# Projections of 192 features with float32 parts: contraction rows split 128 and 64, five products for six

### What does this kernel compute?

```python
def _layernorm(x, eps=1e-05): ...

def _sinkhorn_plan(scores):            # three rounds, in the log domain
    u, v = zeros, zeros
    for _ in range(3):
        u = log_mu - logsumexp(scores + u[:, None] + v[None, :], axis=-1) + u
        v = log_mu - logsumexp(scores + u[:, None] + v[None, :], axis=-2) + v
    return exp(scores + u[:, None] + v[None, :])

h = concat([cls, patches(x) @ W + b, txt])        # 64 images, 274 tokens, 192 features
n = layernorm(h)
q, k, v = heads(n @ Wq + bq), heads(n @ Wk + bk), heads(n @ Wv + bv)   # 12 heads of 16
attn = _sinkhorn_plan(q @ k.T / sqrt(16)) * 274
h = h + layernorm((attn @ v) @ Wo + bo + n) * ln_g + ln_b
W0, W1 = w_fc * C0, w_proj * C1                   # (768, 192) and (192, 768)
out = h + gelu(layernorm(h) @ W0.T + b0) @ W1.T + b1
```

### What does the change do?

The features are split into 128 and 64. The transposed tokens now lie in three slots of 128 rows: the high part of the first 128 features, their low part, and a slot that holds the high part of the last 64 features in rows 0 to 63 and their low part in rows 64 to 127. The weights of the last 64 features stand twice, one copy under the other. A triple of PRODUCTS is (part of the weights, slot of the weights, slot of the tokens), and five products, each with 128 contraction rows, take the place of six with 96; the product of low and low parts of the last 64 features is included in the fifth. The projections of queries and keys and of values change in the same way as that of the feed-forward, which is shown. The lists of calls on all engines are in a new order throughout: TensorE's spare matmuls at the start go from 49 to 43 in those lines that differ, and in two places ScalarE's row of logarithms no longer stands between gelus, so two explicit table loads go.

```diff
-HALF = E // 2
+LAST = E - P
+HALF_ROWS = (P, LAST)
-PRODUCTS = tuple((w, t, half) for w, t in ((0, 0), (1, 0), (0, 1)) for half in range(2))
+PRODUCTS = ((0, 0, 0), (0, 0, 1), (0, 1, 2), (1, 0, 0), (1, 1, 2))
...
-        wqk_part = [sb(f"wqk_{i}", [HALF, 2, BLOCKS, P], F32R) for i in ("high", "low")]
+        wqk_part = [sb(f"wqk_{i}", [P, 2, BLOCKS, P], F32R) for i in ("high", "low")]
...
-        hnT_part = [sb(f"hnT_{i}", [HALF, 2, S], F32R) for i in ("high", "low")]
+        hnT = sb("hnT", [P, 3, S], F32R)
...
-        h2T_part = [sb(f"h2T_{i}", [HALF, 2, S], F32R) for i in ("high", "low")]
+        h2T = sb("h2T", [P, 3, S], F32R)
...
-        POOL_FIRST, POOL_PREPS, VECTOR_PREPS, FFN_PREPS = 3, 32, 10, 52
+        POOL_FIRST, POOL_PREPS, VECTOR_PREPS, FFN_PREPS = 3, 33, 10, 54
...
-                    last = nc.tensor.transpose(bank[0:HALF, P * t:P * t + ROWS[t]],
-                                               src[0:ROWS[t], t, HALF * half:HALF * half + HALF],
-                                               ident[0:ROWS[t], 0:ROWS[t]])
+                    rows, ready = ROWS[t], slice(P * t, P * t + ROWS[t])
+                    if half == 0:
+                        last = nc.tensor.transpose(bank[:, ready], src[0:rows, t, 0:P],
+                                                   ident[0:rows, 0:rows])
+                        continue
+                    last = nc.tensor.transpose(bank[0:LAST, ready], src[0:rows, t, P:E],
+                                               ident[0:rows, 0:rows])
...
-                for i, (w, t, half) in enumerate(PRODUCTS):
-                    last = nc.tensor.matmul(bank[:, 0:S], w0_part[w][:, half, P * c:P * c + P],
-                                            h2T_part[t][:, half, :],
+                for i, (w, slot, t) in enumerate(PRODUCTS):
+                    last = nc.tensor.matmul(bank[:, 0:S], w0_part[w][:, slot, P * c:P * c + P],
+                                            h2T[:, t, :],
                                             start=(i == 0), stop=(i == len(PRODUCTS) - 1))
...
-            def split_high(job, image, dst, ready):
+            def split_high(job, image, half, tokens, ready):
+                rows = HALF_ROWS[half]
                 act.wait_ge(*full(job, image))
                 bank = held(job, image)
-                nc.scalar.activation(dst, bank[0:dst.shape[0], 0:S], ACT.Copy).then_inc(ready, 1)
+                nc.scalar.activation(tokens[0:rows, 2 * half, :], bank[0:rows, 0:S], ACT.Copy)\
+                    .then_inc(ready, 1)
...
-            def split_low(job, image, half, high, low, ready):
+            def split_low(job, image, half, tokens, ready):
                 dve.wait_ge(*full(job, image))
                 bank = held(job, image)
                 dve.wait_ge(ready, 2 * image + half + 1)
-                nc.vector.tensor_tensor(low, bank[0:HALF, 0:S], high.bitcast(F32), ALU.subtract)\
+                if half == 0:
+                    nc.vector.tensor_tensor(tokens[:, 1, :], bank[:, 0:S], tokens[:, 0, :].bitcast(F32),
+                                            ALU.subtract).then_inc(freed(job, image), 1)
+                    return
+                nc.vector.tensor_tensor(tokens[LAST:P, 2, :], bank[0:LAST, 0:S],
+                                        tokens[0:LAST, 2, :].bitcast(F32), ALU.subtract)\
                     .then_inc(freed(job, image), 1)
...
+                for lo in (0, LAST):
+                    rows = slice(lo, lo + EMBED_CHOICES[1] - P)
+                    scaled(pool.tensor_copy(pair_last[rows, :], pair[rows, 1, :]))
...
             gelu(4, 0)
             gelu(4, 1)
             gelu(4, 2)
-            load_exp_table()
-            a_rows(5)
             gelu(4, 3)
...
     def halves(w):
-        return w.reshape(2, HALF, -1).transpose(1, 0, 2)
+        first, last = w[0:P], w[P:E]
+        return np.stack([first, np.concatenate([last, last], axis=0)], axis=1)
```

More of the change, by code:

```diff
@@ new lines, in _ @@
+            project(1, 1, 5)
+            scores(0, FIRST, 7, 7)
+            project(1, 2, 0)
+            scores(0, FIRST, 8, 3, 1, 4, 2, 6, 7, 3, 1, 4)
+            values(1, 2, 2)
+            scores(0, FIRST, 17, 6, 7, 5, 3, 1, 4, 6, 7, 5, 3)
+            embed(2, 0, 1)
+            embed(2, 1, 4)
+            turn_logs("L", 0, 0, 6)
+            spare(8, 7)
+            scores(1, FIRST, 0, 7, 5)
+            spare(3, 3)
+            scores(0, COLUMNS, 0, 3)
+            scores(1, FIRST, 2, 1)
@@ new lines, in _ @@
+            scores(0, COLUMNS, 1, 4)
+            scores(1, FIRST, 3, 6)
+            scores(0, COLUMNS, 2, 2, 0, 7, 5)
+            values(1, 1, 3)
+            scores(0, COLUMNS, 6, 4, 2, 0, 7, 5, 3)
+            values(1, 0, 4)
+            scores(0, COLUMNS, 12, 2, 0, 4, 7, 5, 3)
+            scores(1, FIRST, 4, 2)
+            scores(0, COLUMNS, 18, 0, 4, 7, 5, 3, 0, 4, 7, 5)
+            embed(3, 0, 3)
+            turn_hn(2, 0, 0)
+            spare(3, 4)
+            turn_logs("M", 0, 1, 4)
@@ new lines, in _ @@
+            scores(1, FIRST, 5, 7, 5)
+            turn_hn(2, 1, 1)
+            scores(1, FIRST, 7, 6, 3, 2)
+            embed(3, 1, 4)
+            scores(0, PLAN, 0, 7, 5, 6)
+            scores(1, FIRST, 10, 0)
+            project(2, 0, 1)
+            scores(0, PLAN, 3, 3, 2, 7)
+            values(2, 0, 5)
+            scores(0, PLAN, 6, 6, 3, 2, 1, 4)
+            project(2, 1, 7)
+            scores(0, PLAN, 11, 6, 3)
+            project(2, 2, 2)
+            scores(0, PLAN, 13, 1)
+            scores(1, FIRST, 11, 4)
@@ L677, in _ @@
+            t4(0, 1)
+            values(2, 1, 0)
+            scores(1, FIRST, 24, 4, 5)
+            h5(0, 0, 1)
+            scores(1, FIRST, 26, 6)
             h5(0, 1)
-            values(2, 2, 1)
             h5(0, 2)
[L680 to L685, removed]
+            values(2, 2, 2)
+            turn_logs("L", 1, 0, 3)
+            t5(0, 7)
@@ L686, in _ @@
+            scores(2, FIRST, 0, 4, 5, 6, 0, 1)
+            h6(0, 0, 3)
             h6(0, 1)
+            scores(1, COLUMNS, 0, 7, 4, 5)
             h6(0, 2)
[L688 to L697, removed]
@@ new lines, in _ @@
+            out_proj(0, 0, 1)
+            scores(1, COLUMNS, 21, 2, 5, 6)
+            out_proj(0, 1, 0)
+            scores(2, FIRST, 6, 7)
+            scores(1, COLUMNS, 24, 1)
+            turn_hn(3, 0, 4)
+            scores(1, COLUMNS, 25, 3)
+            scores(2, FIRST, 7, 2)
+            scores(1, COLUMNS, 26, 5)
+            out_proj(0, 2, 6)
+            scores(2, FIRST, 8, 1)
+            embed(4, 0, 0)
+            turn_logs("M", 1, 1, 3)
+            scores(2, FIRST, 9, 5, 7)
+            turn_hn(3, 1, 2)
@@ new lines, in _ @@
+            embed(4, 1, 1)
+            scores(1, PLAN, 0, 4, 6, 3)
+            values(3, 0, 5)
+            scores(1, PLAN, 3, 2, 7)
+            project(3, 0, 4)
+            scores(1, PLAN, 5, 6, 3, 0, 2, 7, 6)
+            project(3, 1, 3)
+            scores(1, PLAN, 11, 0, 5, 2, 7)
+            project(3, 2, 4)
+            scores(1, PLAN, 15, 6, 0, 5, 2, 7, 1)
+            turn_h2(0, 0, 6)
+            scores(1, PLAN, 21, 0, 3, 5)
+            scores(2, FIRST, 11, 2)
+            h4(1, 0, 7)
@@ L738, in _ @@
+            ffn_up(0, 0, 5)
+            scores(2, FIRST, 21, 4, 3)
             t4(1, 7)
-            values(3, 1, 2)
-            scores(2, FIRST, 23, 0, 4, 3, 7)
-            h5(1, 0, 1)
+            scores(2, FIRST, 23, 2)
+            ffn_up(0, 1, 0)
+            scores(2, FIRST, 24, 1, 6, 7)
+            h5(1, 0, 4)
             h5(1, 1)
             h5(1, 2)
[L744 to L747, removed]
@@ L748, in _ @@
-            scores(3, FIRST, 1, 7)
-            ffn_up(0, 4, 1)
-            scores(3, FIRST, 2, 0)
-            ffn_up(0, 5, 6)
-            t5(1, 5)
-            scores(2, COLUMNS, 0, 2, 3, 1)
+            values(3, 2, 3)
+            turn_logs("L", 2, 0, 2)
+            ffn_up(0, 2, 1)
+            t5(1, 6)
+            scores(3, FIRST, 0, 7, 4)
+            ffn_up(0, 3, 2)
+            scores(3, FIRST, 2, 3)
+            ffn_up(0, 4, 6)
+            scores(3, FIRST, 3, 5)
+            ffn_up(0, 5, 0)
@@ new lines, in _ @@
+            scores(3, FIRST, 7, 3)
+            turn_hn(4, 0, 4)
+            turn_hn(4, 1, 2)
+            scores(3, FIRST, 8, 5)
+            embed(5, 1, 0)
+            scores(2, PLAN, 0, 6, 1, 3, 4, 2)
+            project(4, 0, 5)
+            scores(2, PLAN, 5, 6, 1, 3, 4)
+            project(4, 1, 2)
+            scores(2, PLAN, 9, 5, 6)
+            values(4, 0, 7)
+            scores(2, PLAN, 11, 1, 3, 4, 5, 0)
+            project(4, 2, 6)
+            scores(2, PLAN, 16, 1, 3, 2, 4)
@@ L893, in _ @@
-            scores(4, FIRST, 22, 6)
-            ffn_up(2, 1, 4)
-            scores(4, FIRST, 23, 1, 7, 5, 0)
-            values(5, 2, 2)
-            h5(3, 0, 6)
+            values(4, 2, 6)
+            scores(3, COLUMNS, 17, 4, 1, 3)
+            out_proj(2, 0, 2)
```

(193 more changed lines are left out.)

1511 lines of the change are left out of this document (630 added, 881 removed).

### Where does the old version spend its time?

One profiled execution on the slowest core, in us unless ns is written; L12 is line 12 of the kernel. 1 busy time (PEld: TensorE's weight loads), 2 busy tenths in 40 slices (PEclk: granted clock), 3 DMA queues, 4 the chain that ended last, 5 costly groups with the idle time before them and its releaser, 6 DMA issues.

```text
span 518.5 us, 13817 instructions; the slowest of 8 cores (510.2 to 518.5 us)
## 1 busy us (share of the span) xinstructions
PE 472.3 (91%) x4948; PEld 312.9 (60%) x4948; DVE 360.0 (69%) x1262; ACT 369.3 (71%) x1463; POOL 130.4 (25%) x208
## 2 busy tenths in 40 slices
PE   7799798997999999999999999988998999799966
PEld 7687655454657675667566666564755365446655
DVE  5449867678976998599948976798588656730430
ACT  1109688766888869887988798977997898575011
POOL 4347426972620222202500230006000100010020
PEclk9889959899999999999999999998999799989968
DMA  7653210230122002310420012201120001000000
GB/s 159 163 141 73 70 39 9 70 106 13 54 61 73 8 9 72 107 30 3 112 72 28 2 34 67 58 17 53 34 58 3 19 3 34 3 18 23 12 18 18
DMA packets 34142, 25.22 MB, mean 49 GB/s; under 512 B 6481, under 2 KB 32346, under 8 KB 34074
## 3 DMA queue, kind: packets, MB, share of 16 engines
q1 hardware_dynamic: 31786, 22.84, 16.2%
q10 hardware_dynamic: 2288, 1.50, 1.3%
HBM read 10.57 MB, written 2.81 MB: 26 GB/s over the span
## 4 chain that ended last, share of the span: by engine, by line
PE 49%; DVE 18%; ACT 12%; SPq 8%; DMA 6%; issue 4%; POOL 1%; ACTq 1%; DVEq 0%; POOLq 0%
PE bank L368 9%; PE bank L509 7%; PE bank L348 6%; SPq L306 5%; PE bank L381 5%; ACT G L1626 5%; ACT PL L1626 4%; PE bank L464 4%; PE bank L531 4%; PE bank L544 3%; DMA h_sb<-in_txt 3%; PE bank L561 2%; DVE neg_r L2001 2%; DVE neg_c L2001 2%; PE bank L486 2%
## 5 line engine op out<-in xcount | busy, mean ns | idle before, releaser
L1626 ACT ACTIVATE bank<-bank,neg_r 128x274 f32<-128x274 f32 x216 | 101.1, 477 | 29.3 <-DVE neg_r L2001 28.4
L1626 ACT ACTIVATE G<-bank,neg_c 128x274 f32<-128x274 f32 x216 | 103.0, 510 | 9.2 <-DVE neg_c L2001 7.3
L2001 DVE TENSOR_REDUCE neg_c<-bank 128x1 f32<-128x274 f32 x216 | 82.1, 431 | 20.3 <-PE bank L348 19.3
L2001 DVE TENSOR_REDUCE neg_r<-bank 128x1 f32<-128x274 f32 x216 | 84.7, 431 | 14.4 <-PE bank L348 13.5
L1626 ACT ACTIVATE PL<-bank 128x274 f32<-128x274 f32 x216 | 83.5, 444 | 13.0 <-PE bank L348 13.0
L348 PE MATMUL bank<-k_stack,q_stack 96*128 96x274 bf16 (+1 forms) x384 | 80.1, 290 | 6.5 <-DMA k_stack<-log_rest 2.4
L1482 POOL TENSOR_TENSOR rstd_b<-mv_b,minus_half 128x3 f32<-128x3 f32 x8 | 7.2, 898 | 215.2 <-DVE mv_b L2152 215.2
L348 PEld LDWEIGHTS bank<-k_stack,q_stack 96*128 96x128 bf16 (+1 forms) x384 | 31.5, 98 | 38.6 <-ACT PL L1626 11.0
L1626 ACT ACTIVATION_READ_ACCUMULATOR PL<-bank 128x1 f32 x216 | 54.6, 253 | 0.0
L1626 ACT ACTIVATION_READ_ACCUMULATOR G<-bank,neg_c 128x1 f32 x216 | 48.7, 226 | 0.0
L1626 ACT ACTIVATION_READ_ACCUMULATOR bank<-bank,neg_r 128x1 f32 x216 | 47.5, 220 | 0.0
(11 more groups left out here) (186 smaller groups left out, 932.9 us busy)
## 6 DMA issues: line engine op xcount, KB each, us to landing
x_sb<-in_x SPq DMA_DIRECT2D x7, 588.0 KB, 4.6
q_stack<-qk_parts SPq DMA_DIRECT2D x48, 72.0 KB, 2.7
k_stack<-qk_parts SPq DMA_DIRECT2D x42, 72.0 KB, 2.7
a_spread<-a_rows_dram SPq DMA_DIRECT2D x32, 68.5 KB
q_stack<-qk_parts SPq DMA_DIRECT2D x48, 36.0 KB, 2.0
out_tokens<-out_sb SPq DMA_DIRECT2D x8, 192.0 KB
k_stack<-qk_parts SPq DMA_DIRECT2D x42, 36.0 KB, 2.1
a_rows_dram<-a_row SPq DMA_DIRECT2D x8, 137.0 KB, 2.2
```

The lines of the kernel that those rows point to most:

```text
L1626: nc.scalar.activation(dst, bank[:, 0:S], ACT.Exp, accum_out=total[:, col:col + 1], **bias).then_inc(freed(job, image), 1)
L2001: nc.vector.tensor_reduce((neg_r, neg_c)[phase][:, col:col + 1], tile[:, 0:S], op=ALU.max, axis=AX_X, negate=True).then_inc(max_ready[phas ...
```

### What were the times without the change?

| | before |
|---|---|
| time, median of 3 runs | 522.19 us (521.07 to 528.81) |
| profiled execution, its own time | 520.28 us |
| span of its slowest core | 518.5 us |
| spans of the 8 cores | 510.2 to 518.5 us |
| TensorE busy | 472.3 us (91%), 4948 matmuls |
| ScalarE busy | 369.3 us (71%) |
| VectorE busy | 360.0 us (69%) |
| GpSimd busy | 130.4 us (25%) |
| chain that ended last | TensorE 49%, VectorE 18%, ScalarE 12% |

### What did the forecast say?

The prediction took TensorE to set the pace where the projections run, with ScalarE close behind. From 522.2 us it took 9 us for products and 1 us for table loads: 512 us, range 503 to 520.

### Faster or slower?

Slower: a run takes 0.72% more time than it did.

The changed kernel took 526.13 us (median of 20 runs, 521.23 to 530.09) beside 522.15 us for the kernel before (20 runs in the same session). The ratio is 1.0072, with a 95% interval of 1.005 to 1.0094: slower by 0.7%, not faster by 2%. The profiled execution of the changed kernel took 526.21 us, with spans of 511.9 to 524.5 us over the cores.

A forecast was written before the change was run, and what follows sets the result against it.

The forecast's parts named there:

- A product costs 0.13 us, and 128 rows cost no more than 96.: TensorE's projections: 0.13 us per feed-forward product, 0.15 queries and keys, 0.11 values; time per product unchanged with 128 rows.
- Three quarters of the 12 us saved on TensorE lie on the path, 9 us.: TensorE's projections: 88 products fewer save 11.6 us, plus 0.6 in the last image; 9 us of 12 shorten the time.
- The reordering is worth 1 us, for four table loads saved.: ScalarE: the new order saves four table loads of 1.28 us, 5 us; as ScalarE is second, 1 us counts.
- GpSimd's weight preparation grows by two small operations, for nothing.: GpSimd, ahead of the first feed-forward: two small operations more in weight preparation, counted as nothing.
- its other side: Reordered engines wait more for each other, TensorE's saving becomes waits: 518 to 521 us, or 526 with a poor first 150.

### Why was the prediction wrong?

**The main cause.** The kernel got slower because the new order of work costs more than the five products bring: with six products in the new order it took 1.0093 of the time before, 4.8 us more, and with five products in the old order 0.9949, 2.7 us less. The cost of the new order that could be isolated is one blocked DMA call that stands in front of an urgent one. With the load of image 5's text put behind the spread of image 1's row (the row of factors that the attention's output is multiplied by, spread over the partitions), and nothing else changed, the changed kernel went from 1.0072 of the time before to 0.9974: 5.1 us, give or take 2.5, as much as the whole loss of 0.7% (3.8 us). In the trace of core 5 SyncE's queue stands from 161.4 to 166.9 us at the text, for GpSimd; the spread lands at 176.0 us, TensorE waits 2.4 us for the context (the attention's output, multiplied by that row), and as a mean of the cores the stretch between ScalarE's two sums of logarithms of image 2 takes 30.3 us instead of 26.1. With the exchange it took 26.6 us.

**Step by step.**

- *A product costs 0.13 us, and 128 rows cost no more than 96.* Right: six took 0.76 us, five take 0.63 to 0.64 us. For queries and keys the forecast had 0.15 us, and whole groups became shorter by 0.14 (0.87 us for 1.01); for values it had 0.11, and they became shorter by 0.12.
- *Three quarters of the 12 us saved on TensorE lie on the path, 9 us.* Wrong, and the larger error. With the five products in the old order the kernel gained 0.51% (0.16 to 0.86), 2.7 us. In the profiled executions every sum of logarithms to 444 us came within 1 us of its old place. The step failed at the reading of the busy share. TensorE stood at 49.5 us in 50, but a score tile that comes alone counts about 0.29 us of busy time, while five in a row took 0.76 us in the timeline of before, 0.15 us each. So busy time held slack, and ScalarE's tiles were right behind: the chain moved onto them, with 23% of it on ScalarE where it was 12%. The chain shows the move; that the slack is what hid it is our reading.
- *The reordering is worth 1 us, for four table loads saved.* Wrong in sign. The loads were saved (ScalarE 362.5 us busy for 369.3), and the new order with six products took 1.0093 of the time before, 4.8 us more. The forecast took a change of order as neutral and looked into none of the queues. It named engines that wait more for each other as its other side, at 518 to 521 us with a poor start at 526; that last number is the one that came, though the queue's stall is at 161 us, behind the first 150.
- *GpSimd's weight preparation grows by two small operations, for nothing.* Right for the two operations: with five products in the old order the second sum of logarithms of image 1 came at 126.1 us, at 125.3 before. Wrong for what the preparation does in its new place, ahead of the first image's statistics: there VectorE stood behind GpSimd for 6.4 us (3.58 + 3.84 us for operations of 0.36 and 0.62), and the stretch that holds it, between the two sums of logarithms of image 1, took 30.8 us for 24.6. With GpSimd's work moved back behind those statistics the kernel wasn't faster (1.0132), because it then fell on three other operations of VectorE, 5.45 us for 1.06. So this is a second stall of the new order, of some 4 us in its stretch; what it costs the kernel wasn't isolated. All of the loss, 9 us, lies before 190 us, and 6 us of it are won back behind.

**What remains.** Without the queue's stall the changed kernel is level with the one before (0.9974, 0.9931 to 1.0017). The old order with five products is at 0.9949 (0.9914 to 0.9984); those two can't be told apart. In the new order the first 100 us took 2 to 4 us more (103.0 to 105.1 us for 100.7), and three profiled executions with the same calls there gave 103.0, 103.2 and 105.1; how much of it is real wasn't isolated.

**The clock.** The granted clock was lower in the new order (mean of a core 0.940, before 0.953). It wasn't shown to be a cause: with 67 more spare matmuls it was 0.951 again, and the time stayed (1.0098), and two cores at a full 1.00 from 116 to 128 us took as long for the stretch around it (30.9 and 31.5 us for 30.5); with the two DMA calls exchanged it stayed at 0.940, and the time was that of before (0.9974).

### What carries over to other kernels?

Before a reordering is called neutral, read the DMA queues in order: a transfer that waits for a slow engine must not stand ahead of one that the next product needs, and a single exchange was worth 1% here. The same holds for a long GpSimd operation: look what VectorE does beside it. A saving on an engine that shows over 95% busy is worth its cost only where the chain shows that engine in one unbroken run; where another engine is 7 us in 50 behind, test with the old order first, so that the part and the order are measured apart. To find out where a reordered kernel loses, compare landmarks that all versions share, stretch by stretch, and when a repaired stretch leaves its loss in the next one, look there for the same stall before calling it harmless: here a moved operation held up another three.

### What did the runs show of the hardware?

**Less work on TensorE brought it a lower clock.** With 264 of the products left out, the eight cores had clocks of 0.91 to 0.97 between 200 and 400 us, for 0.98 to 1.00 with all five products; TensorE was busy for 182.6 to 184.6 us of the 200 there, for 188.7 to 190.0, and on core 3 a half sum took 471 ns for 395. Of the two levels, 1.2 and 2.4 GHz, the lower one was thus granted more often. In the changed kernel the clock between 116 and 124 us was 0.59 as a mean of the cores, and TensorE had been busy for 3.4 us of the 8 from 112 to 120 us. The Trainium skill ("TensorE: Matmul & The Clock Gate", Part 1) says that the gate is set by how busy TensorE has been of late; the traces agree in direction.

**VectorE stood still beside GpSimd.** One VectorE operation on 128x192 elements took 3.58 us instead of 0.36 and ended 0.2 us after GpSimd's copy of 128x1536 elements in SBUF; on the same core it took 0.67 us once that copy was moved away. At the copy's new place, beside it and the subtraction of 3.43 us that follows, three operations of VectorE took 5.45 us instead of 1.06 and ended 0.2 us after the subtraction. In the kernel before four maxima of VectorE over a PSUM bank took 1.47 us beside the same subtraction, no longer than elsewhere. The Trainium skill ("GPSIMD Engine Reference", 1. Specifications) lists GpSimd's SBUF interfaces as shared with VectorE, with contention for VectorE instructions that have two SBUF inputs; the operation that was held has two (v_rest and w_b), so the trace agrees.
